# Half of the score tiles accumulate onto negative maxima written into their PSUM banks beforehand

**Profile.** One profiled execution on the slowest core, in us unless ns is written; L12 is line 12 of the kernel. 1 busy time (PEld: TensorE's weight loads), 2 busy tenths in 40 slices (PEclk: granted clock), 3 DMA queues, 4 the chain that ended last, 5 costly groups with the idle time before them and its releaser, 6 DMA issues. The chain is left out here.

```text
span 3679.1 us, 69836 instructions
## 1 busy us (share of the span) xinstructions
PE 3552.7 (97%) x22106; PEld 2307.7 (63%) x22106; DVE 3004.0 (82%) x4377; ACT 1719.3 (47%) x3196; POOL 2786.8 (76%) x1407
## 2 busy tenths in 40 slices
PE   6999999999999999999999999999999997899999
PEld 4666556555655555665565556556666663788888
DVE  6788888888888788888888888888877777799998
ACT  2444444444444444444444444444444443455555
POOL 2888888888888888888888888889888886122222
PEclk7999999999999999999999999999999998899999
DMA  4112111121112111211121112111211002333332
GB/s 179 59 59 80 63 53 51 61 81 54 59 61 81 57 61 61 78 61 62 59 81 62 60 56 79 61 61 59 76 53 53 36 36 67 90 95 100 96 94 72
DMA packets 200227, 254.52 MB, mean 69 GB/s; under 512 B 17760, under 2 KB 141152, under 8 KB 195424
## 3 DMA queue, kind: packets, MB, share of 16 engines
q1 hardware_dynamic: 190688, 242.16, 19.3%
q10 hardware_dynamic: 9216, 8.39, 0.6%
HBM read 119.41 MB, written 61.08 MB: 49 GB/s over the span
## 5 line engine op out<-in xcount | busy, mean ns | idle before, releaser
L398 POOL TENSOR_TENSOR prob_sum<-prob_sum,prob 128x1024 f32<-128x1024 f32 x762 | 1883.6, 2472 | 310.8 <-ACT prob L461 270.6
L461 ACT ACTIVATE prob<-scores 128x512 f32<-128x512 f32 x2048 | 1087.1, 598 | 918.7 <-PE scores L674 888.4
L599 DVE TENSOR_REDUCE row_max<-max_scores 128x1 f32<-128x512 f32 x1536 | 1010.2, 686 | 328.8 <-PE max_scores L713 310.1
L839 PE MATMUL attn_out<-prob,v 128*64 128x512 f32 x4096 | 932.6, 597 | 0.0
L662 PE MATMUL scores<-q_hi,k_hi 64*128 64x512 f32 x2048 | 823.0, 404 | 1.7 <-issue 1.7
L674 PE MATMUL scores<-neg_max,ones_rows 64*128 64x512 f32 x2048 | 795.6, 389 | 0.1
L666 PE MATMUL scores<-q_hi,k_lo 64*128 64x512 f32 x2048 | 795.6, 390 | 0.0
L670 PE MATMUL scores<-q_lo,k_hi 64*128 64x512 f32 x2048 | 795.5, 389 | 0.0
L839 PEld LDWEIGHTS attn_out<-prob,v 128*64 128x64 f32 x4096 | 286.0, 137 | 559.5 <-issue 558.2
L713 PE MATMUL max_scores<-k_hi,q_hi 64*128 64x512 f32 x1536 | 548.4, 410 | 9.3 <-DVE k_lo L640 3.0
L662 PEld LDWEIGHTS scores<-q_hi,k_hi 64*128 64x128 f32 x2048 | 375.5, 184 | 255.4 <-issue 207.8
(11 more groups left out here) (134 smaller groups left out, 5015.3 us busy)
## 6 DMA issues: line engine op xcount, KB each, us to landing
rows<-rows SPq DMA_DIRECT2D x512, 128.0 KB, 2.0
w_group<-w_parts SPq DMA_DIRECT2D x30, 1536.0 KB, 6.8
attn_normalised<-z_stage SPq DMA_DIRECT2D x128, 256.0 KB, 2.0
v<-attn_normalised SPq DMA_DIRECT2D x64, 512.0 KB, 4.1
x_turned_parts<-x_tile_parts SPq DMA_DIRECT2D x49, 256.0 KB, 2.7
xt_batch<-x_turned_parts SPq DMA_DIRECT2D x7, 1792.0 KB, 10.4
x_in<-in_x SPq DMA_DIRECT2D x64, 128.0 KB, 3.8
out_y<-result ACTq DMA_DIRECT2D x64, 128.0 KB, 1.7
```

The source lines that it names most:

```text
L398: nc.gpsimd.tensor_tensor(psums[half][:, :, :], a, prob[:, n % RING, :, :], ALU.add).then_inc(added, 1)
L461: nc.scalar.activation(prob[:, n % RING, e, :], S[e][n % 2][:, :], ACT.Exp).then_inc(exped[e], 1)
L599: nc.vector.reduce_max(mx[1 - u][:, e, n // 2, n % 2:n % 2 + 1], bank_of(e, jj)[:, :], axis=AX.X)\
L839: nc.tensor.matmul(O[rows(e), :], V[k // 2 % 2][:, j, col:col + DH], prob[:, n % RING, e, :], start=j == 0, stop=j == 7).then_inc(pv_made[ ...
```

**Starting point.**

| | before |
|---|---|
| median of three runs | 3682.24 us |
| the profiled execution | 3680.91 us, span 3679.1 us |
| mean granted TensorE clock | 0.988 |
| TensorE matmul busy | 3552.7 us (97%) |
| VectorE busy | 3004.0 us (82%) |
| GpSimd busy | 2786.8 us (76%) |
| ScalarE busy | 1719.3 us (47%) |

**Task.**

```python
q = apply_rotary(q, cos, sin) * DHEAD ** (-0.5)
k = apply_rotary(k, cos, sin)
kt = jnp.einsum('bhnd,hde->bhne', k, W_bilinear)
sim = jnp.einsum('bhid,bhjd->bhij', q, kt)
attn = jax.nn.softmax(sim, axis=-1)
out = jnp.einsum('bhij,bhjd->bhid', attn, v)
...
x = x + _L0_attn_ref(_layernorm(x, axis=-1), ...)
x = x + _L0_ffn_ref(_layernorm(x, axis=-1), ...)
```

**Modification.** In every quarter the first two score tiles of each head (`SEEDED = 2` of four) lose the fourth matmul. Instead ScalarE copies the negative maxima, broadcast over the partitions, into their PSUM banks after the last exponential of the quarter before, and the three matmuls accumulate onto them. The maxima now travel in two halves: each half is negated, turned (one more transpose per span) and copied in one piece instead of a high and a low part; one DMA writes the rows that the fourth matmul reads, another writes them to DRAM and a third reads them back into all 128 partitions. The tile norm moves from VectorE to ScalarE, with an offset that VectorE makes; ScalarE's copy of the rotated queries moves behind the copies of the keys. Four extra matmuls open the score banks once.

```diff
-TILE = lambda jj: [(part, jj) for part in range(4)]
+SEEDED = 2
+TILE = lambda jj: [(part, jj) for part in range(3 if jj < SEEDED else 4)]
...
+            def max_rows(t, h):
+                wait(sp, nm_hi, 2 * (t + 1) + h + 1)
+                at_rest()
+                sp.dma_start(NM[0:DH + 1:DH, cols(h)].bitcast(F), nmt[32 * h:32 * h + 8, :].bitcast(F)).then_inc(nm_in[h], 16)
+                wait(sp, seed_in[h], 16 * (t + 1))
+                at_rest()
+                sp.dma_start(nm_scr[h].rearrange("(r c) -> r c", c=P), nmt[32 * h:32 * h + 8, :].bitcast(F)).then_inc(nm_out[h], 16)
+
+            def max_seeds(t, h):
+                wait(sp, nm_out[h], 16 * (t + 2))
+                at_rest()
+                for e in two:
+                    wait(sp, seeded[e], 8 * t + 4 * h + 4)
+                    at_rest()
+                sp.dma_start(seeds[:, h, :, :].rearrange("p e c -> p (e c)"), nm_scr[h].partition_broadcast(P)).then_inc(seed_in[h], 16)
...
+            def seed(t, q):
+                h = q // 2
+                wait(act, seed_in[h], 16 * (t + 1))
+                for i in range(SEEDED):
+                    for e in (1, 0):
+                        if q:
+                            wait(act, exped[e], 16 * t + 4 * q - 1 + i)
+                        else:
+                            wait(act, exped[e], 16 * t - 1 + i)
+                        nc.scalar.activation(S[e][i][:, :], seeds[:, h, e, :], ACT.Copy).then_inc(seeded[e], 1)
+
+            def max_row(t, h):
+                wait(act, nm_turned, 2 * (t + 1) + h + 1)
+                wait(act, nm_in[h], 16 * (t + 1))
+                wait(act, nm_out[h], 16 * (t + 1))
+                nc.scalar.activation(nmt[32 * h:32 * h + 8, :], X[1][32 * h:32 * h + 8, 0:P], ACT.Copy).then_inc(nm_hi, 1)
...
                 for q in range(QUADS):
+                    if q == 2 and has_tile(k):
+                        wait(act, x_off, t + 3)
+                        wait(act, x_turned, t + 2)
+                        nc.scalar.activation(xn[:, :], xin[u][:, :], ACT.Identity, scale=xrs[:, :], bias=xoff[:, :]).then_inc(x_normed, 1)
...
+                    if attn and q < 3:
+                        seed(t, q + 1)
+                    if q == 1 and prep:
+                        max_row(t, 0)
...
+                        if prep:
+                            seed(t + 1, 0)
...
-            def normalise(t, u):
+            def offset(t):
                 wait(dve, x_rs, t + 3)
-                wait(dve, x_turned, t + 2)
-                nc.vector.scalar_tensor_tensor(xn[:, :], xin[u][:, :], xmv[:, 0:1], xrs[:, 0:1].to_broadcast([P, DIM]),
-                                               ALU.subtract, ALU.mult).then_inc(x_normed, 1)
+                wait(dve, x_normed, t + 2)
+                nc.vector.tensor_scalar(xoff[:, :], xmv[:, 0:1], xrs[:, 0:1], -1.0, ALU.mult, ALU.mult).then_inc(x_off, 1)
...
                 if part == 0:
-                    wait(pe, exped[e], 16 * t + n - 1)
+                    if n % 4 < SEEDED:
+                        wait(pe, seeded[e], 8 * t + n // 4 * SEEDED + n % 4 + 1)
+                    else:
+                        wait(pe, exped[e], 16 * t + n - 1)
...
-                    nc.tensor.matmul(out, KH[u][rows(e), keys], QH[u][rows(e), q], start=True, stop=False)
+                    nc.tensor.matmul(out, KH[u][rows(e), keys], QH[u][rows(e), q], start=n % 4 >= SEEDED, stop=False,
+                                     skip_group_check=True)
...
+            def turn_max(t, h):
+                wait(pe, negm_made, 2 * (t + 1) + h + 1)
+                nc.tensor.transpose(X[1][:, 0:P], negm[:, :], ident[:, :]).then_inc(nm_turned, 1)
...
+                    if q == 1 and prep:
+                        turn_max(t, 0)
...
                         if prep:
-                            wait(pe, negm_made, t + 2)
-                            nc.tensor.transpose(X[1][:, 0:P], negm[:, :], ident[:, :]).then_inc(nm_turned, 1)
+                            turn_max(t, 1)
```

More of the change, by code:

```diff
@@ L175, in adds_by, with attention @@
     return 7 * (n // 8) + max(n % 8, 1)
-def attention(nc, x, xt_scr, w_scr, z_scr, w_out, late, late_in, stage, XT, W, V, WB, prob, space, ident, gam, alpha, ffn_in, ffn_parts, next_loads):
+def attention(nc, x, xt_scr, w_scr, z_scr, nm_scr, w_out, late, late_in, stage, XT, W, V, WB, prob, space, ident, gam, alpha, ffn_in, ffn_parts, next_loads):
     with ExitStack() as ctx:
@@ L188, in attention @@
         KL = [sb(f"k_lo{u}", [P, N], R) for u in two]
-        NM = [sb(f"neg_max{u}", [P, N], R) for u in two]
+        NM = sb("neg_max", [P, N], R)
+        seeds = sb("neg_max_seeds", [P, 2, 2, HALF], F)
         psums = [sb(f"prob_sum{h}", [P, 2, HALF], F) for h in two]
@@ L195, in attention @@
         xparts = [sb(f"x_tile_parts{u}", [P, 2, KT, P], R) for u in two]
-        xstats, xmv, xvar, xrs = (sb(f"x_{n}", [P, w], F) for n, w in (("stats", 6), ("mv", 2), ("var", 1), ("rs", 1)))
+        xstats, xmv, xvar, xrs, xoff = (sb(f"x_{n}", [P, w], F) for n, w in (
+            ("stats", 6), ("mv", 2), ("var", 1), ("rs", 1), ("offset", 1)))
         halfpow = sb("halfpow2", [P, 1], F)
@@ L203, in attention @@
         negm = sb("neg_max_cols", [P, P], F)
-        nmt = sb("neg_max_parts", [16, 2, P], R)
+        nmt = sb("neg_max_rows", [DH, P], R)
         ones = sb("ones2", [P, DH], F)
@@ L220, in attention @@
         v_made, v_copied, kt_made = sem("v_made"), sem("v_copied"), sem("keys_made")
-        negm_made, nm_turned, nm_hi, nm_lo, nm_in = (sem(x) for x in ("neg_max_made", "max_turned", "max_hi", "max_lo", "max_in"))
+        negm_made, nm_turned, nm_hi = (sem(x) for x in ("neg_max_made", "max_turned", "max_hi"))
+        nm_in, nm_out, seed_in = ([sem(f"{n}{h}") for h in two] for n in ("max_in", "max_out", "seed_in"))
+        seeded, opened = per_head("scores_seeded"), sem("score_banks_opened")
         l_made, inv_made, z_copied, z_made = (sem(x) for x in ("sums_made", "sums_inverted", "z_copied", "z_made"))
@@ L225, in attention @@
         x_in, x_stored = sem("x_in2"), [sem(f"x_stored2{u}") for u in two]
-        x_stats, x_aggr, x_var, x_rs, x_normed, x_turned, x_hi, x_lo = (sem(f"x2_{n}") for n in (
-            "stats", "aggr", "var", "rs", "normed", "turned", "hi", "lo"))
+        x_stats, x_aggr, x_var, x_rs, x_off, x_normed, x_turned, x_hi, x_lo = (sem(f"x2_{n}") for n in (
+            "stats", "aggr", "var", "rs", "offset", "normed", "turned", "hi", "lo"))
         ffn_sum, ffn_total, ffn_scaled, tern_made, wo_made = (sem(f"ffn_{n}") for n in ("sums", "total", "scaled", "ternary", "wo_split"))
@@ L265, in _ @@
         def _(sp):
-            for s in swap_in[K] + swap_in[Q] + z_stored + [nm_in, x_in] + x_stored:
+            for s in swap_in[K] + swap_in[Q] + z_stored + nm_in + nm_out + seed_in + [x_in] + x_stored:
                 sp.sem_inc(s, CREDIT)
@@ L333, in span @@
                         swap(Q, t, c)
+                if prep:
+                    max_rows(t, 0)
+                if proj:
                     p = (k + 2) % PAIRS
@@ L354, in span @@
                 if prep:
[L355 to L358, removed]
+                    max_seeds(t, 0)
+                    max_rows(t, 1)
                 if attn:
                     store_z(t, 0)
+                if prep:
+                    max_seeds(t, 1)
                 if k == -2:
@@ L364, in span @@
                         sp.dma_start(w_scr[2 + g], stage[g].bitcast(F)).then_inc(w_out, 16)
-                    sp.wait_ge(zeroed, 6)
+                    sp.wait_ge(zeroed, 5)
             pairs(sp, span)
@@ L431, in _ @@
         def _(act):
-            for s in exped + hi_made + [v_copied, nm_hi, z_copied, x_hi]:
+            for s in exped + hi_made + seeded + [v_copied, nm_hi, z_copied, x_normed, x_hi]:
                 act.sem_inc(s, CREDIT)
@@ L480, in span @@
                     if q == 3:
[L481 to L485, removed]
                         def keys(c):
@@ L493, in span @@
                         if prep:
-                            wait(act, nm_turned, t + 2)
-                            wait(act, nm_in, 32 * (t + 1))
-                            nc.scalar.activation(nmt[:, 0, :], X[1][0:16, 0:P], ACT.Copy).then_inc(nm_hi, 1)
+                            max_row(t, 1)
                         if proj:
                             keys(1)
+                        if proj:
+                            wait(act, rot_made[Q], t + 3)
+                            for e in two:
+                                wait(act, s_made[e], 16 * t + 16)
+                            nc.scalar.activation(QH[u][:, :], rot[Q][:, :], ACT.Copy).then_inc(hi_made[Q], 1)
+                        if k == -1:
+                            act.wait_ge(opened, 4)
+                        if prep:
+                            seed(t + 1, 0)
             pairs(act, span)
@@ L503, in _ @@
         def _(dve):
```

(51 more changed lines are left out.)

**Predicted.** TensorE was taken to bound the attention part: 0.48 us saved a quarter, 1.9 us a span, 1.6 after the added transpose, about 1.2 after reduction waits; 77 us over 64 spans gave 3605 us, range 3565 to 3650.

**After the run.**

| | before | after |
|---|---|---|
| median, runs side by side | 3682.06 us (3680.34 to 3682.27) | 3568.52 us (3564.90 to 3568.89) |
| profiled span | 3679.1 us | 3566.5 us |
| mean granted TensorE clock | 0.988 | 0.990 |

What follows compares the result with a forecast made beforehand.

Steps and rivals of the forecast that it cites:

- TensorE bounds the span: Attention part: TensorE busy 47.24 us of a 48 us span, so work leaving its queue shortens the span.
- Seeds less their costs bring 1.2 us a span, 77 us: Whole span: shorter steps less the extra transpose and reduction waits leave about 1.2 us, 77 us in 64 spans.
- the extra transpose: TensorE's queue, once a span: one added transpose was to cost at most 0.28 us.
- The sum: Span savings totalled: 1.6 us a span, about 100 us over 62 full spans; then 1.2 us in 64, 77 us.
- Two steps fewer save 0.48 us a quarter, less 0.1 us at its end for the sixth reduction (and 0.2 us in the last quarter for the eighth): Each quarter: 18 steps of 0.24 us for 20; projection waits for sixth reduction, last quarter's maxima transpose for eighth.
- The norm's 2.67 us on VectorE is off the path: Tile norm on VectorE: its 2.67 us was taken to lie off the path, as was the split of the maxima.
- ScalarE has room for 16 seeds of 0.54 us: ScalarE, each span: 8.6 us of seeds on top of 22 fit while TensorE projects and multiplies by values.
- The feared jam at the end of a span: ScalarE's serial queue delays first scores over 0.5 us, GpSimd the rest; span grows 0.5 us, about 3710 us; slower: 0.07.

**Why the prediction was right in direction and a third too small.**

The main cause of the 113.5 us is that the seeds take two of the 20 steps out of each quarter of TensorE's work. They act in two ways. The shorter steps themselves are worth 74 us: with the seeds taken out of the changed kernel and the norm left on ScalarE it took 3642.5 us in place of 3568.5. And they end a wait of 0.8 us that TensorE had for the tile norm in 54 spans, worth some 40 us: with the seeds, but the norm left on VectorE, the kernel took 3567.3 us, and with neither seeds nor the norm's move 3681.2. So the seeds alone bring the whole gain. The norm's move to ScalarE ends the same wait by itself (the kernel before with that alone took 3640.1 us in place of 3681.0, 41 us less), but adds nothing beside the seeds.

- **TensorE bounds the span.** Right: it is busy 97% before and after, and the time followed its queue.
- **Seeds less their costs bring 1.2 us a span, 77 us.** Close: 72 us, or 1.1 us a span, lie between the kernel before with the norm moved (3640.1 us) and the changed kernel (3568.5 us). In part this is luck, as the errors of two terms offset each other. The steps gave 1.1 us a span where about 1.4 were counted, and the extra transpose of 0.20 us cost 0.13 net, as the second quarter's projections got 0.07 shorter, where 0.28 was counted. The sum was also taken over 62 spans once and over 64 the second time, which makes 2 us.
- **Two steps fewer save 0.48 us a quarter, less 0.1 us at its end for the sixth reduction (and 0.2 us in the last quarter for the eighth).** The place was wrong. The fourth quarter's steps went from 4.81 to 4.49 us and the work behind them kept its time: 0.32 us from the last step to the keys before and after, keys 1.82 us, transpose 0.20. The missing 0.16 us lie in the middle of the steps, but for some 0.02: a step costs 0.23 us and not 0.24, as the 4.85 us of a quarter hold two longer gaps, behind the first step and behind the last. The fourth maximum matmul comes one step earlier relative to the first reduction, and the third score tile of one head meets the end of the first exponential; the steps there follow by 0.34 and 0.31 us in place of 0.23, and weight loads that waited for exponentials rose from 14 to 113. With the matmul put one step later, the shortest quarters fell to 4.39 us but the kernel only to 3561.5 us, within the scatter, and the loads' waits for exponentials rose to 266, so how much each of the two costs stays open.
- **The norm's 2.67 us on VectorE is off the path.** This step failed, and its 41 us are why the time came out 36.5 us below the forecast of 3605 us. VectorE had idle time in total (39.7 us busy in 48), but in the value quarter the transposes stood right behind the norm: their weight loads waited 49.8 us in 54 spans for it. The list of waits names ScalarE's copy of the values for the larger part of the matmul's wait (11.4 of 16.7 us between 1200 and 2400 us), an instruction that ended at nearly the same moment; with the norm alone moved the 0.8 us were gone (values 2.97 us in place of 3.77), so it was the norm.
- **What the failed step also missed: the norm's length was a matter of timing.** In the kernel before it was issued just as a 2.4 us add of GpSimd began, and took 2.68 us. With the seeds and the norm left on VectorE it took 0.58 us and the kernel 3567.3 us, the same as with the norm moved. With a useless 0.54 us instruction ahead of GpSimd's add, the kernel before had a norm of 0.48 us and took 3642.3 us. So in the change itself either part alone would have freed the wait, and the seeds did it by bringing the norm 0.3 us forward, from 5.86 to 5.55 us after the quarter's start, while the add came at 5.80. With neither, the maxima still sent in two halves, the kernel took 3681.2 us: the halves are worth nothing by themselves.
- **ScalarE has room for 16 seeds of 0.54 us.** Right: the 420 seeds between 1200 and 2400 us took 226.8 us, which is 0.54 us each (one by itself lasts 0.60, but two in a row overlap), all of ScalarE's busy time rose by 564 us, and in those 1200 us TensorE waited 0.5 us for one of them. The feared jam at the end of a span did not come, and GpSimd, 88% busy in a span before, did not hold it up.

The parts of 74 and 41 us sum to 115 us against 113.5. One small thing stays open: all five kernels of the experiments that keep 20 steps took 4.83 to 4.84 us for them in the third and fourth quarters, where the kernel before took 4.79 and 4.81. With the first two quarters this makes 6 to 8 us a run; why is not known.

**What to carry to other kernels.**

Where VectorE reads two SBUF operands while GpSimd works through long instructions, compare the VectorE instruction's shortest duration with its median: a wide gap (0.47 and 2.68 us here) can be a wait for the other engine. Here another moment of issue, a short instruction ahead of GpSimd's, or another engine for the norm each ended it. Work that is off the path by its engine's busy share can still end one stage last, so ask of each instruction that moves who waits for it, and look at the weight loads as well as at the matmuls. When steps are cut from an interleaved stream, the handovers inside it come closer together, and part of the cut can turn into waits there, as 0.14 of 0.46 us did in the fourth quarter here.

**What the runs showed of the hardware that was not expected.**

A 128x256 norm with two SBUF operands took 0.48 us alone, 0.58 us when issued about 0.25 us before GpSimd's 128x1024 add began, and 2.68 us when issued as it began. The same holds the other way: in the kernel before, the 63 adds that come behind VectorE's 128x1024 subtraction took about 3.35 us in place of 2.41. Reductions that read PSUM ran beside the adds at 0.68 us without a sign of it. The 0.54 us power of one column on GpSimd did not hold up the norm issued 0.03 us behind it (0.48 us). The Trainium skill's page "SBUF — State Buffer", section "🔬 SBUF: two separate sides", has whoever starts first keep the pair for its whole instruction; for the long adds the traces agree to within 0.2 us, for this short one, which also reads SBUF, no wait is seen in 53 of 54 spans.

A ScalarE copy of 128x512 float32 from SBUF into a PSUM bank takes 0.60 us, the same as an exponential out of one, and matmuls that accumulate onto it keep their pace of 0.23 us a step. A step of two 64-row matmuls of 512 columns takes about 0.23 us at full granted clock; a matmul behind a wait opened a gap of 0.31 to 0.34 us to the next in the same stream.
